# Second pass of a retention layer with a routed FFN: first tile stored in two halves, first product without unread products before it

## The chip, the cores and the metric

The kernel runs on one Trainium2 chip, on 8 NeuronCores. Each core computes one of 8 independent sequences with the same program; no core waits for another. The metric is the device time of one execution in microseconds, that of the slowest core. Granted clock means the share of TensorE's full 2.4 GHz that the chip gave it (0.5 is 1.2 GHz).

## What is computed

Per sequence: x is 4096 tokens by 1024. Layer 0 adds a retention block, then a routed feed-forward block.

```python
x = x + attn(layernorm(x))       # q,k,v: 1024/1024/2048 wide, 8 heads, decayed causal retention,
                                 # group norm, silu gate, projection 2048 -> 1024
# feed-forward part; z is the layernorm of the new x
z_sent = jnp.mean(z, axis=1)                       # mean over all tokens of the sequence
probs  = softmax(batchnorm(z_sent) @ Wr + br)      # 8 experts
idx    = argmax(probs); gate = probs[idx]
h = relu(z @ W_down[idx] + b_down[idx])            # 1024 -> 64
y = h @ W_up[idx] + b_up[idx]                      # 64 -> 1024
x = x + y * gate
```

The expert depends on the mean over all tokens, so the feed-forward part can only start once the whole first part of a sequence is done. Inputs and outputs are float32; the products are in bfloat16.

## The kernel before

The sequence is cut into 32 tiles of 128 tokens (`NT` = 32). The first pass takes the tiles through the retention block, with all weights resident in SBUF, and writes the new x of tiles 0 to 27 to a DRAM buffer. It fills the span up to about 1018 us. As it ends, the weights' space is free, and the new x comes back into it (`xs2[t]`). TensorE, ScalarE, VectorE and GpSimd then normalize tiles (`norm2`), transpose them (`ty`, evicted by `ev_y` into `zt2`) and work out the expert. GpSimd fetches that expert's weights by one indirect DMA into `we`.

The program is written by hand, one instruction stream per engine. Each stream runs in its own order and waits on semaphores (`wait_ge`), also within one engine.

The second pass is what the change touches. The tiles go in groups `HG`: (0,), (1,), then pairs (2, 3) to (30, 31).

- TensorE waits at lines 912 to 914 for `we`, for the exponentials of the router and for a free bank, and makes the bias product (line 915).
- `h_mm(g)` makes the down product of group g: 8 products of 128 columns per tile (line 926), with 64 result partitions.
- `relu(g)` on ScalarE (line 1577) turns it into `hT`.
- `y_mm(t)` makes the up product of tile t: two products of 512 columns with 68 rows (line 943), into four banks in turn (`PY`: `PA0`, `PA1`, `PO0`, `PO1`). Ahead of the first one TensorE waits four times: for `relu` (line 933) and three times for things that were done long before (lines 935 to 937).
- `y_add(t, n)` on VectorE (line 1377) adds half n of the result to `xs2[t]` in place and counts `y_add`.
- SP stores tile t once both its halves are added (lines 406, 407) and at the end waits for all stores (line 408).

TensorE's order is `h_mm(0)`, `h_mm(1)`, `keep_busy(2)`, `y_mm(0)`, `h_mm(2)`, `y_mm(1)`, `h_mm(3)`, `y_mm(2)`, two transposes, `y_mm(3)`, and so on. `keep_busy(n)` (line 877) makes n products of 512 columns into `PO0` that nobody reads. It is called ahead of the wait for `we`, too: twice with 2 between transposes and once with 14.

Of the kernel before, what the change touches and what calls it, by code (L numbers as in the profile page):

```python
# [16 lines left out]
NT = T // 128  # L17
# [69 lines left out]
def build_nc():  # L87
# [13 lines left out]
    d_out = nc.dram_tensor("out", [NT, 128, D], F32, kind="ExternalOutput").ap()  # L101
# [98 lines left out]
    def ao_of(t):  # L200
# [3 lines left out]
    xs2 = ([w_sb[:, t // 2, (t % 2) * 4:(t % 2) * 4 + 4, :].rearrange("p k n -> p (k n)").bitcast(F32)  # L204
            for t in range(24)]
           + [wp_sb[:, 2 * (t - 24):2 * (t - 24) + 2, :].rearrange("p k n -> p (k n)").bitcast(F32)
              for t in range(24, 28)]
           + [x_sb[t % 4][:] for t in range(28, 32)])
# [63 lines left out]
    def on_pe(t):  # L272
        return t < PQK or t == NT - 1
# [41 lines left out]
    with contextlib.ExitStack() as stack:  # L315
        S = {n: stack.enter_context(nc.semaphore(n)) for n in names}
# [3 lines left out]
        @block.sync  # L320
        def _(E):
            E.dma_start(out=x_sb[0][:], in_=d_x[0]).then_inc(S["x_in0"], 16)

            def store_xp(t):
                E.wait_ge(S["xadd"], 2 * t + 2)
                E.dma_start(out=d_xp[t], in_=x_sb[t % 4][:]).then_inc(S[f"xp_out{t % 4}"], 16)

            def load_x(t):
                E.wait_ge(S[f"xp_out{t % 4}"], 16 * (t // 4))
                E.wait_ge(S["zacc"], t - 3)  # L330
                E.dma_start(out=x_sb[t % 4][:], in_=d_x[t]).then_inc(S[f"x_in{t % 4}"], 16)

            def tr_z(t):
                E.wait_ge(S["z"], t + 1)
                if t >= 2:
                    E.wait_ge(S["a_mm"], A_SEQ[(11, t - 2)] + 1)
                E.dma_start_transpose(out=zT[t % 2][:].rearrange("p (k n) -> p k n", n=128), in_=z_sb[:]
                                      ).then_inc(S[f"zT{t % 2}"], 16)

            def tr_q(t):  # L340
                E.wait_ge(S["qr"], t + 1)
                if t > 0:
                    E.wait_ge(S["o_mm"], 4 * t)
                E.dma_start_transpose(out=qT[:].rearrange("p (k n) -> p k n", n=128), in_=qr[:]
                                      ).then_inc(S["qT"], 16)

            def tr_k(t):
                E.wait_ge(S["kr"], t + 1)
                if t > 0:
                    E.wait_ge(S["s_mm"], 2 * t)  # L350
                E.dma_start_transpose(out=kT[:].rearrange("p (k n) -> p k n", n=128), in_=kr[t % 2][:]
                                      ).then_inc(S["kT"], 16)

            def tr_g(t, h):
                E.wait_ge(S["gg"], 2 * t + h + 1)
                if t > 0 and h == 0:
                    E.wait_ge(S["a_mm"], A_SEQ[("p1", t - 1)] + 1)
                E.dma_start_transpose(out=ggT[:, h * 1024:(h + 1) * 1024].rearrange("p (k n) -> p k n", n=128),
                                      in_=ao[:, h * 1024:(h + 1) * 1024]).then_inc(S[f"ggT{h}"], 16)

            E.wait_ge(S["kr"], 2)
            E.dma_start(out=zacc[:], in_=d_x[4]).then_inc(S["x4c"], 16)
            E.wait_ge(S["qr"], 3)
            E.dma_start(out=tabq[:], in_=d_tabs[3, :, 0]).then_inc(S["tabq_in"], 16)
            E.wait_ge(S["kr"], 3)
            E.dma_start(out=tabk[:], in_=d_tabs[3, :, 1]).then_inc(S["tabk_in"], 16)
            for i in range(3, NT):
                if not on_pe(i):
                    tr_q(i)
                else:  # L370
                    E.wait_ge(S["qr"], i + 1)
                if i + 1 < NT:
                    E.dma_start(out=tabq[:], in_=d_tabs[i + 1, :, 0]).then_inc(S["tabq_in"], 16)
                if not on_pe(i):
                    tr_k(i)
                elif i + 1 < NT:
                    E.wait_ge(S["kr"], i + 1)
                if i + 1 < NT:
                    E.dma_start(out=tabk[:], in_=d_tabs[i + 1, :, 1]).then_inc(S["tabk_in"], 16)
                if PZ <= i + 1 < NT:  # L380
                    tr_z(i + 1)
                if i == 3:
                    store_xp(0)
                    load_x(4)
                if i - 2 < 28:
                    store_xp(i - 2)
                if i - 1 not in PG:
                    tr_g(i - 1, 0)
                    tr_g(i - 1, 1)
                if i + 2 < NT:  # L390
                    load_x(i + 2)

            for t in range(24):
                if t == 16:
                    E.wait_ge(S["ws"], 3)
                    E.dma_start_transpose(out=wtr_u.rearrange("p (k n) -> p k n", n=128), in_=ws_u
                                          ).then_inc(S["wtr"], 16)
                E.wait_ge(S["a_mm"], A_SEQ[(t // 2, NT - 1)] + 1)
                E.wait_ge(S[f"xp_out{t % 4}"], 16 * (t // 4 + 1))
                E.dma_start(out=xs2[t], in_=d_xp[t]).then_inc(S[f"xq_in{t}"], 16)  # L400
            for t in range(24, 28):
                E.wait_ge(S["a_mm"], A_SEQ[("p1", NT - 1)] + 1)
                E.wait_ge(S[f"xp_out{t % 4}"], 16 * (t // 4 + 1))
                E.dma_start(out=xs2[t], in_=d_xp[t]).then_inc(S[f"xq_in{t}"], 16)
            for t in range(NT):
                E.wait_ge(S["y_add"], 2 * t + 2)
                E.dma_start(out=d_out[t], in_=xs2[t]).then_inc(S["out_st"], 16)
            E.wait_ge(S["out_st"], 16 * NT)


        @block.gpsimd
# [186 lines left out]
        def _(E):  # L598
# [76 lines left out]
            def ty(t):  # L675
                sem, val = z2_done(t)
                E.wait_ge(S[sem], val)
                sem, val = y_bank_free(t)
                E.wait_ge(S[sem], val)
                for k in range(8):  # L680
                    tr = E.transpose(y_bank(t)[:, k * 128:(k + 1) * 128], z2[t % NZ2][:, k * 128:(k + 1) * 128],  # L681
                                     ident[:])
                tr.then_inc(S["ty_mm"], 1)
# [190 lines left out]
            def keep_busy(n):  # L874

                for _ in range(n):
                    E.matmul(PO[0][:], ident[:], wp_sb[:, 15, 0:512], start=True, stop=True)
# [40 lines left out]
            def h_mm(g):  # L918
                if g == 0:
                    E.wait_ge(S["sT"], 2 * NT)  # L920
                elif g > 1:
                    E.wait_ge(S["relu"], g - 1)
                for j, t in enumerate(HG[g]):
                    E.wait_ge(S["zt2"], t + 1)
                    for k in range(KF):
                        mm = E.matmul(PH[g % 2][0:64, j * 128:(j + 1) * 128], we[:, k * 64:(k + 1) * 64],  # L926
                                      zt2[t % NZT][:, k * 128:(k + 1) * 128], start=(k == 0), stop=(k == KF - 1))
                mm.then_inc(S["h_mm"], 1)

            def y_mm(t):  # L930
                g = HG_OF[t]
                if t == HG[g][0]:
                    E.wait_ge(S["relu"], g + 1)
                if t == 0:
                    E.wait_ge(S["hrow"], 1)
                    E.wait_ge(S["ao"], 4 * NT)
                    E.wait_ge(S["st"], 4 * (NT - 1))
                for n in range(2):
                    m = 2 * t + n
                    if m >= 4:  # L940
                        E.wait_ge(S["y_add"], m - 3)
                    j = t - HG[g][0]
                    E.matmul(PY[m % 4][:], hT[g % 4][:, j * 128:(j + 1) * 128],  # L943
                             we[0:68, W_U + n * 512:W_U + (n + 1) * 512], start=True, stop=True
                             ).then_inc(S["y_mm"], 1)

            h_mm(0)
            for g, tiles in enumerate(HG):
                if g + 1 < len(HG):
                    h_mm(g + 1)  # L950
                if g == 0:
                    keep_busy(2)
                for t in tiles:
                    y_mm(t)
                    if t == tiles[0]:
                        for u in TY_WITH.get(g, ()):
                            ty(u)
# [740 lines left out]
```

## Time and profile before

| | |
|---|---|
| Time before, median of 3 runs | 1088.8 us (1088.57 to 1090.2) |
| The profiled execution | 1089.2 us |
| Its slowest span (core 4) | 1087.6 us |
| Spans of the 8 cores | 1084.6 to 1087.6 us |
| Granted clock, mean over the span | 0.994 to 0.996 |
| TensorE products busy | 1048.1 us (96%) |
| VectorE, ScalarE, GpSimd busy | 748.2, 400.5, 249.4 us |
| Moved over HBM | 89.46 MB read, 34.93 MB written |

A span goes from the first to the last instruction of a core; the time of an execution also has what lies around it. The page shows one core, the slowest. Busy shares are averages over a program with two passes of different kind. The last two of its 40 slices, 27.2 us each, are the second pass, and what counts in it has to be read from rows of that stretch. Line numbers (L943) are those of the kernel before. An idle time in square brackets is that of the engine right before the instruction, with what ended it.

### The profile page before, as it was taken

Reading aid. Unit: us, or ns where it says so; the run is one execution under the profiler, and the core shown is the slowest. Engines: PE = TensorE matmul, PEld = TensorE weight load, DVE = VectorE, ACT = ScalarE, POOL = GpSimd, SP = SyncE. Lnnn points to the kernel's source line nnn. Section 1 sums busy time; section 2 is a strip of 40 time slices with the busy share of each in tenths; the row PEclk is TensorE's granted clock in tenths of the full one; section 3 lists DMA queues with packets and bytes.
Section 4 is the critical chain, followed back from the end, with each engine's and each line's share of the span. In section 5 each row is a group of like instructions: output and inputs, shape, how many; then the busy total and the mean of one; then the engine's idle time right before and its main releaser. Section 6 shows DMA issues by size and latency. Waiting matters only on the chain.

```text
span 1087.6 us, 20221 instructions; the slowest of 8 cores (1084.6 to 1087.6 us)
## 1 busy us (share of the span) xinstructions
PE 1048.1 (96%) x5893; PEld 542.8 (50%) x6000; DVE 748.2 (69%) x1838; ACT 400.5 (37%) x732; POOL 249.4 (23%) x364
## 2 busy tenths in 40 slices
PE   4999999999999999999999999999999999999895
PEld 3455554455444454455444554555445554555573
DVE  3346777767777877666677776766677766667685
ACT  2364433333333333333233333333323333335673
POOL 5011112333333332211212221321111111102250
PEclk9999999999999999999999999999999999999997
DMA  9999435444554444454555544434545433339688
GB/s 193 190 187 169 101 107 137 92 108 107 122 113 124 108 106 112 90 116 108 121 122 127 118 101 99 75 97 90 108 108 107 90 92 84 76 73 308 231 332 289
DMA packets 175386, 142.38 MB, mean 131 GB/s; under 512 B 147360, under 2 KB 147552, under 8 KB 173232
## 3 DMA queue, kind: packets, MB, share of 16 engines
q1 hardware_dynamic: 168448, 112.62, 41.3%
q0 software_dynamic: 6400, 28.32, 13.5%
q8 instruction: 53, 0.87, 0.3%
q14 instruction: 53, 0.43, 0.2%
q10 hardware_dynamic: 432, 0.14, 0.1%
HBM read 89.46 MB, written 34.93 MB: 114 GB/s over the span
## 4 chain that ended last, share of the span: by engine, by line
PE 92%; DMA 3%; issue 1%; DVE 1%; ACT 0%; POOL 0%; DVEq 0%; POOLq 0%; ACTq 0%
PE PA L610 59%; PE PA L627 19%; PE PO L707 3%; PE PO L721 3%; PE PO L710 2%; DMA w_sb<-wqkvg 2%; PE PS L694 1%; PE PT L681 1%; PE PT L655 1%; PE PA L926 1%; PE PA L943 1%; PE PS L926 1%; PE PA L644 1%; PE PO L943 1%; DMA wp_sb<-tbl,mask 0%
## 5 line engine op out<-in xcount | busy, mean ns | idle before, releaser
L610 PE MATMUL PA<-w_sb,zT 128*128 128x512 bf16 x2804 | 663.3, 379 | 6.7 <-ACT zT L1390 2.7
L610 PEld LDWEIGHTS PA<-w_sb,zT 128*128 128x128 bf16 x2880 | 278.7, 98 | 283.1 <-issue 3.0
L627 PE MATMUL PA<-wp_sb,aog 128*128 128x512 bf16 x939 | 210.7, 379 | 1.1
L1430 ACT ACTIVATE v_sb<-PA,dneg 128x256 bf16<-128x256 f32 x124 | 58.9, 475 | 325.7 <-PE PA L610 324.8
L627 PEld LDWEIGHTS PA<-wp_sb,aog 128*128 128x128 bf16 x960 | 93.9, 98 | 106.8
L1112 DVE TENSOR_TENSOR sT<-PS,mask 128x512 bf16<-128x512 f32 x64 | 44.2, 691 | 149.1 <-PE PS L694 148.9
L1437 ACT ACTIVATE gate<-PA 128x512 bf16<-128x512 f32 x124 | 74.1, 597 | 141.4 <-PE PA L610 141.3
L1040 DVE BATCH_NORM_STATS2 gst<-aog 128x6 f32<-128x256 bf16 x120 | 51.0, 425 | 77.0 <-ACT aog L1448 76.9
L1105 DVE SCALAR_TENSOR_TENSOR U<-U,dc,PO 128x256 bf16<-128x256 bf16 x240 | 99.4, 474 | 2.4 <-PE PO L721 2.2
L436 POOL TENSOR_TENSOR gve<-gmv,e 128x8 f32<-128x8 f32 x32 | 15.5, 485 | 259.0 <-DVE gmv L1048 259.0
L1448 ACT ACTIVATE aog<-PO 128x512 bf16<-128x512 f32 x120 | 70.9, 592 | 0.6 <-PE PO L710 0.6
L428 POOL TENSOR_SCALAR r1t<-mv 128x1 f32<-128x1 f32 x32 | 7.4, 230 | 261.7 <-DVE mv L980 261.7
L1055 DVE TENSOR_SCALAR aog<-aog,gmv,grs 128x256 bf16<-128x256 bf16 x240 | 64.2, 342 | 3.0 <-POOL grs L440 3.0
L440 POOL TENSOR_TENSOR grs<-gve,nhalf 128x8 f32<-128x8 f32 x32 | 61.6, 1926 | 6.8 <-POOL gve L436 6.6
L707 PE MATMUL PO<-v_sb,sT 128*128 128x256 bf16 x248 | 60.8, 273 | 0.8 <-DVE U L1105 0.8
L710 PE MATMUL PO<-U,qT 128*128 128x256 bf16 x248 | 60.8, 273 | 0.0
L1425 ACT ACTIVATE qn<-PA 128x512 bf16<-128x512 f32 x58 | 34.7, 598 | 69.8 <-PE PA L610 69.8
L1432 ACT ACTIVATE v_sb<-PA,dneg 128x256 bf16<-128x256 f32 x124 | 58.0, 468 | 0.0
L1425 ACT ACTIVATE kn<-PA 128x512 bf16<-128x512 f32 x58 | 34.7, 598 | 62.2 <-PE PA L610 62.2
L444 POOL TENSOR_SCALAR a2t<-mv 128x1 f32<-128x1 f32 x31 | 15.1, 487 | 175.4 <-DVE mv L1082 175.4
L1041 DVE BATCH_NORM_STATS2 gst<-aog 128x6 f32<-128x256 bf16 x120 | 49.1, 409 | 0.0
L1091 DVE SCALAR_TENSOR_TENSOR zacc<-x,a_t,zacc 128x1024 f32<-128x1024 f32 x30 | 46.4, 1547 | 3.7 <-POOL na_t L449 3.7
(278 smaller groups left out, 1097.2 us busy)
## 6 DMA issues: line engine op xcount, KB each, us to landing
x<-x SPq DMA_DIRECT2D x29, 512.0 KB, 4.1
xp<-x SPq DMA_DIRECT2D x28, 512.0 KB, 3.2
w_sb<-wqkvg POOLq DMA_DIRECT2D x12, 1024.0 KB, 40.4
w_sb<-xp SPq DMA_DIRECT2D x24, 512.0 KB, 10.2
out<-w_sb SPq DMA_DIRECT2D x24, 512.0 KB, 4.4
tabq<-tabs SPq DMA_DIRECT2D x29, 256.0 KB, 3.4
tabk<-tabs SPq DMA_DIRECT2D x29, 256.0 KB, 3.5
wp_sb<-wproj POOLq DMA_DIRECT2D x4, 1024.0 KB, 18.4
```

The costliest lines, as they stand in the source:

```text
L440: E.tensor_tensor(grs[:], gve[:], nhalf[:], ALU.pow).then_inc(S["grs"], 1)
L610: mm = E.matmul(PA[n % 3][:], zT_of(t)[:, k * 128:(k + 1) * 128], w_sb[:, nb, k, :], start=(k == 0), stop=(k == KF - 1))
L627: mm = E.matmul(PA[n % 3][:], g, wp_sb[:, vt, h * 512:(h + 1) * 512], start=(vt == 0), stop=(vt == 15))
L707: mm = E.matmul(PO[p % 2][:, hh * 256:(hh + 1) * 256], sT[:, h * 128:(h + 1) * 128], v_of(t)[:, h * 256:(h + 1) * 256], start=True, stop=( ...
L710: mm = E.matmul(PO[p % 2][:, hh * 256:(hh + 1) * 256], qT[:, h * 128:(h + 1) * 128], U[:, h * 256:(h + 1) * 256], start=False, stop=True)
L1055: last = E.tensor_scalar(o, o, gmv[:, h, 0:1], grs[:, h:h + 1], ALU.subtract, ALU.mult)
L1105: last = E.scalar_tensor_tensor(u, u, dc[:, h:h + 1], kv, ALU.mult, ALU.add)
L1425: E.activation(full[:, (nb % 2) * 512:(nb % 2 + 1) * 512], PA[n % 3][:], AF.Copy).then_inc(S["a_ev"], 1)
L1430: E.activation(v_of(t)[:, h * 256:(h + 1) * 256], PA[n % 3][:, 0:256], AF.Copy, scale=dneg[:, h:h + 1])
L1432: E.activation(v_of(t)[:, (h + 1) * 256:(h + 2) * 256], PA[n % 3][:, 256:512], AF.Copy, scale=dneg[:, h + 1:h + 2]).then_inc(S["a_ev"], 1)
L1437: E.activation(gate_of(t)[:, (nb - 8) * 512:(nb - 7) * 512], PA[n % 3][:], AF.Silu).then_inc(S["a_ev"], 1)
L1448: E.activation(ao_of(t)[:, p * 512:(p + 1) * 512], PO[p % 2][:], AF.Copy).then_inc(S["ao"], 1)
```

## The change

The first tile's store is split. SP waits for the first addition and stores columns 0 to 511, then waits for the second and stores columns 512 to 1023; tiles 1 to 31 are stored as before. The last wait counts 33 stores in place of 32. On TensorE, `keep_busy(2)` between `h_mm(1)` and `y_mm(0)` is taken out. Nothing else is changed.

```diff
--- before.py
+++ after.py
@@ -402,10 +402,14 @@
                 E.wait_ge(S["a_mm"], A_SEQ[("p1", NT - 1)] + 1)
                 E.wait_ge(S[f"xp_out{t % 4}"], 16 * (t // 4 + 1))
                 E.dma_start(out=xs2[t], in_=d_xp[t]).then_inc(S[f"xq_in{t}"], 16)
-            for t in range(NT):
+            for h in range(2):
+                s = slice(h * 512, (h + 1) * 512)
+                E.wait_ge(S["y_add"], h + 1)
+                E.dma_start(out=d_out[0][:, s], in_=xs2[0][:, s]).then_inc(S["out_st"], 16)
+            for t in range(1, NT):
                 E.wait_ge(S["y_add"], 2 * t + 2)
                 E.dma_start(out=d_out[t], in_=xs2[t]).then_inc(S["out_st"], 16)
-            E.wait_ge(S["out_st"], 16 * NT)
+            E.wait_ge(S["out_st"], 16 * (NT + 1))
 
 
         @block.gpsimd
@@ -948,8 +952,6 @@
             for g, tiles in enumerate(HG):
                 if g + 1 < len(HG):
                     h_mm(g + 1)
-                if g == 0:
-                    keep_busy(2)
                 for t in tiles:
                     y_mm(t)
                     if t == tiles[0]:
```

## Rows read from the trace of the kernel before

**Rows 1.** the page, part 4: shares of the chain that ended last, by engine

```profile
PE 92%; DMA 3%; issue 1%; DVE 1%; ACT 0%; POOL 0%; DVEq 0%; POOLq 0%; ACTq 0%
```

**Rows 2.** spans: us from first to last instruction, mean granted clock, by core

```profile
core 1: 1085.9 us, clock 0.995
core 2: 1087.5 us, clock 0.994
...
core 4: 1087.6 us, clock 0.994
```

**Rows 3.** chain in order of time, core 4 (start us, us, what)

```profile
1029.93 0.35 issue
...
1031.33 0.29 ACT qT L1577
...
1032.35 0.59 PE PA L943 x2
...
1035.50 0.54 PE PA L943 x2
...
1038.38 0.54 PE PA L943 x2
```

**Rows 4.** timeline, core 4 (start us, us, engine line op out<-in xcount [idle before <-releaser])

```profile
1030.29 0.25 PE L915 MATMUL PT<-mask,wp_sb 128*64 128x1 f32 x2 [1.02 <-DMA wp_sb<-tbl,mask]
...
1031.33 0.45 ACT L1577 ACTIVATE qT<-PA,mask 64x128 bf16<-64x128 f32 x1 [3.27 <-PE PA L926]
1031.50 0.11 PEld L877 LDWEIGHTS PO<-wp_sb,ident 128*128 128x128 bf16 x2
...
1031.73 0.38 PE L877 MATMUL PO<-wp_sb,ident 128*128 128x512 bf16 x1 [0.16 <-issue]
...
1032.35 0.59 PE L943 MATMUL PA<-wp_sb,qT 68*128 68x512 bf16 x2 [0.23 <-ACT qT L1577]
...
1032.90 1.29 DVE L1377 TENSOR_TENSOR w_sb<-PA,w_sb 128x512 f32<-128x512 f32 x2 [2.04 <-PE PA L943]
```

**Rows 5.** tile `out`, core 4, from 1070 us on (issue ns min/median/max; landing us)

```profile
L407 SPq DMA_DIRECT2D out<-x x4: 332/358/1298, 1073.8 to 1077.4; - x4
...
DMA to landing us min/median/max: 5.8/6.5/9.9
```

**Rows 6.** timeline of TensorE, core 1, 1020 to 1033.5 us

```profile
1023.89 0.37 PE L905 MATMUL PS<-mask 128*128 128x8 f32 x2 [0.88 <-DVE mask L1335]
1024.12 1.01 PE L681 MATMUL PT<-ident,qr 128*128 128x128 bf16 x8
...
1028.38 3.19 PE L877 MATMUL PO<-wp_sb,ident 128*128 128x512 bf16 x14
```

**Rows 7.** chain in order of time, core 1

```profile
1032.46 0.29 ACT qT L1577
...
1033.38 0.59 PE PA L943 x2
```

**Rows 8.** stretches, core 1 (busy us and count by engine, PEclk granted, DMA share, GB/s)

```profile
1024.00:1026.00 2.00, 2.00 (x15) 1.44 (x16) 1.32 (x6) 1.07 (x2) 0.00 (x0) 0.52 0.97 367
```

**Rows 9.** timeline of TensorE, core 5, 1020 to 1033.5 us

```profile
1023.98 0.61 PE L681 MATMUL PT<-ident,qr 128*128 128x128 bf16 x8
...
1026.62 3.19 PE L877 MATMUL PO<-wp_sb,ident 128*128 128x512 bf16 x14
```

**Rows 10.** tile `out`, core 4, from 1034 to 1045 us

```profile
L407 SPq DMA_DIRECT2D out<-w_sb x8: 332/332/338, 1034.3 to 1044.4; - x8
...
DMA to landing us min/median/max: 2.8/3.1/4.0
```

**Rows 11.** the page, part 6: DMA issues (KB each, median us to landing)

```profile
tabq<-tabs SPq DMA_DIRECT2D x29, 256.0 KB, 3.4
```

**Rows 12.** stretches, core 4

```profile
1038.00:1040.00 2.00, 2.00 (x27) 1.42 (x24) 1.74 (x4) 1.62 (x3) 1.70 (x2) 1.00 0.91 367
...
1080.00:1082.00 2.00, 0.00 (x0) 0.00 (x0) 0.00 (x0) 0.00 (x0) 0.00 (x0) 0.50 1.04 360
```

## The prediction, made before the changed kernel ran

> **What bounds the kernel now.** I read the page's chain first: TensorE carries 92% of it [rows 1], so a change counts only where it moves TensorE, or what follows TensorE's last product. The change touches the second pass, so I read the spans of the cores next, since the time is that of the slowest: core 4 with 1087.6 us, core 2 with 1087.5, core 1 with 1085.9 [rows 2]; the page's head gives 1084.6 for the shortest. Then the chain in order of time, to see what releases the first product of line 943, then the store rows, to see what the end waits for.
>
> Three stretches matter. (a) The indirect load of `we` has landed at 1029.93 and been waited for by 1030.29. The two `h_mm` groups follow, the first `relu` (line 1577) starts at 1031.33, and the first `y_mm` product starts at 1032.35 [rows 3, 4]. (b) From there TensorE runs a pair of tiles every 2.88 us (1035.50 to 1038.38) [rows 3]. (c) At the end VectorE has the last additions, the last store is issued at 1077.4, and the longest landing comes 9.9 us after its issue [rows 5]: 1077.4 + 9.9 = 1087.3, 0.3 us short of the span's end. So the last 10 us of core 4 are the stores alone.
>
> The sum is made against the profiled execution: 1089.2 us, its slowest span 1087.6, and 1.6 us around it. The median of the runs shown is 1088.8, so 0.4 us come off.
>
> **Part 1: `keep_busy(2)` is gone.** It issues two weight loads and two 512-column products. What one such product occupies comes from the run of 14 on core 1: 3.19 us less the 0.38 us of one, over 13, is 0.216 us [rows 4, 6]. So 2 x 0.216 = 0.43 us of TensorE time is removed between 1031.5 and 1031.95 (the second starts at 1031.73, plus 0.22) [rows 4].
>
> Is that time on the path? The next product needs the first `relu`, which ends at 1031.33 + 0.45 = 1031.78, and stands behind four semaphore waits (lines 933, 935 to 937). It starts at 1032.35 [rows 4]: 0.57 us after the end of `relu`, 0.40 us after the second unread product has left the array free. Which one binds? The row of the landing gives a price for a row of waits with nothing in flight on TensorE: 0.35 us from landing to the first product through three waits (lines 912 to 914) [rows 3]. Four waits at that rate are 0.35 x 4/3 = 0.47 us: 1031.78 + 0.47 = 1032.25 for a product that starts at 1032.35. The chain, too, goes back from line 943 to ScalarE's line 1577 and not to line 877 [rows 3]. On core 1, with the same two products in front, the first product comes 1033.38 - 1032.46 = 0.92 us after its `relu` starts, against 1.02 on core 4 [rows 3, 7], so a tenth of a microsecond is open without any change. The gain from the shorter queue is bounded by 0 (there are fewer instructions, so no loss by this way) and 0.43 us, all of the removed time. I take 0.05, since the row of the three waits is nearest.
>
> What covers the removed products is that wait itself. No engine reads their bank: `PO0` is overwritten by `y_mm` of tile 1. Nothing else is queued differently on TensorE.
>
> The removed products also kept TensorE busy between two idle stretches: 1.02 us before 1030.29 (the load of `we`), and the one before 1032.35, which grows from 0.23 us to about 0.8, as the removed work began at 1031.50 [rows 4]. Core 1 shows what idling can cost here. After it had waited 0.88 us for VectorE ahead of line 905 its clock fell: the stretch from 1024 to 1026 has a granted clock of 0.52, that is 1.2 GHz nearly throughout in place of 2.4 [rows 6, 8]. From its first transposes at 1024.12 to its run of 14 at 1028.38 it took 4.26 us; core 5 took 1026.62 - 1023.98 = 2.64 for the same work [rows 6, 9]. One fall costs 1.62 us of a stretch where TensorE is never idle. In the loop of the second pass a pair has 2.88 us, of which the products fill 4 x 0.216 (512 columns) and 32 x 0.054 (128 columns, a quarter), 2.6 us or nine tenths, so the price there is 1.62 x 0.9 = 1.5 us; a fall that starts in the wait before 1032.35 costs less, down to nothing.
>
> How likely is it? At line 905 all cores have the same gaps and one of eight fell. The changed place has gaps of like size (1.02 and 0.8 beside 0.88), so I give each core between 1 in 8 and 3 in 8. For three cores that end late, at least one falls with 1 - (7/8)^3 = 0.33 to 1 - (5/8)^3 = 0.76. Does a late TensorE move the end? Every store but tile 0's is issued behind it, the pairs have no slack to catch up (2.88 us of TensorE each), and the stores end the core, so it passes on nearly whole. On core 4 or 2 that is +1.5 (1087.6 + 1.5 = 1089.1). On a core of 1086.2, 1.4 us shorter than core 4, it is 1087.7, +0.1. On core 1 (1085.9) it is 1087.4 and hidden. Taken over a late core, +0.1 to +1.5, the middle 0.9.
>
> **Part 2: tile 0 in two halves.** SP gains one wait and one DMA issue. An addition takes 0.6 us start to start (two in 1.29 us from 1032.90, one being 0.69 long) [rows 4], so the first half is ready 0.6 us before the second. The issue takes 0.33 us [rows 10], is over before the second addition ends, and nothing else is in SP's queue then: 0 on the path. Behind the second wait stand the stores of tiles 1 to 31, whose own waits come 1.4 us and more later. The final wait counts one DMA more. The two halves write the same 512 KB with rows of 2 KB instead of 4 KB; at worst each takes as long as the 256 KB loads of `tabq`, 3.4 us to landing, against 2.8 to 4.0 for a whole early store [rows 10, 11]. Nobody waits for tile 0's landing but the last wait of the program, 50 us later. What would be gained is 0.6 us, if the write queue were full from tile 0 on. The rows say that it is not: the first eight stores land 2.8 to 4.0 us after issue and the DMA share is 0.91 at 1038, with 367 GB/s; by 1080 it is full (1.04, 360 GB/s) and landings take up to 9.9 [rows 5, 10, 12]. An idle spell of the queue after tile 0 swallows what tile 0 gains. I take 0 of the range 0 to 0.6.
>
> The Trainium skill's page "DMA: Bandwidth & Descriptors" (section Rules for kernel authors) speaks against splitting: two transfers of a tile's halves share the same engines and serialize, so one transfer is to be used. By that rule two `tabq`-like transfers in a row would take 6.8 us instead of 4.0, +2.8 for tile 0, still far from the end. No run here has a halved store yet.
>
> **The rivals.**
> - *Nothing moves.* The waits hide the removed products, no late core falls, tile 0's gain is swallowed. For it: the chain [rows 3], and seven of eight cores that kept 2.4 GHz through like gaps. It gives 1087.6 - 0.05 + 1.6 = 1089.15, and less 0.4 for the median 1088.75, say 1088.8.
> - *Both gains arrive.* The first product starts 0.43 us sooner and the write queue is the limit from the first byte, so the earlier half counts up to 0.6 as well: -0.43 to -1.03 us, 1087.8 to 1088.4, middle 1088.1. For it: the late stores wait on a full queue [rows 5, 12]. Against it: the first eight stores, up to 1044, still land within 4.0 us [rows 10]. The Trainium skill's "HBM Reference" (section Specifications (TRN2)) has two cores share a stack, with about 358 GB/s each when both stream; the 360 of the late row agrees [rows 12], and were it the limit throughout, the end would hang on the first byte.
> - *Slower by more than 0.2%.* The place is the start of the second pass on core 2 or 4. If the clock stays at 1.2 GHz for two such stretches instead of one, the price is 2 x 1.5 = 3.0 us: 1087.6 + 3.0 + 1.6 - 0.4 = 1091.8. It decides from 2.2 us of delay on (0.2%), one and a half falls. Against it: the fall on core 1 was over by 1028 to judge by its run of 14, 3.19 us long as on core 5 [rows 6, 9].
>
> **How the numbers follow.** The forecast is that TensorE's clock falls once on a late core in the typical run: 1088.8 + 0.9 = 1089.7. Chances: this 0.42; nothing moves 0.37; both gains 0.12; two falls 0.09. The range holds the first two and part of the third: from 1088.1 to 1088.8 + 1.5 + 0.5 for the run-to-run spread seen before (1088.6 to 1090.2) = 1090.8. About 0.2% (2.2 us) is what a measurement of this kernel can tell from no change. The largest gain, 1.03 us, is less than half of that, so faster gets 0.02, for something that no row shows. Slower gets 0.10, the two falls and a little more. The rest, 0.88, is within.
>
> **What would show it.** Right: line 943's first product still about 1.0 us after the first `relu` starts, with TensorE idle about 0.8 us before it; 1077.4 - 1032.35 = 45.1 us from that product to the last issue on cores that keep 2.4 GHz; first half of tile 0 issued near 1033.7; a granted clock below 1.00 in a two-microsecond stretch between 1030 and 1038 on one to three cores, whose last issue is up to 1.5 us later. Wrong: the first product follows `relu` by 0.7 us (then the products were in its way), or no core falls in any run, or the landing after the last issue shrinks by 0.6 us on all cores (then the half store counts).

## The result and the profile after

| | before | after |
|---|---|---|
| Median of 17 runs of each, on one chip | 1089.45 us | 1091.23 us |
| After to before, 95% interval | | 1.0018 [1.0011, 1.0024] |
| The profiled execution | 1089.2 us | 1091.58 us |
| Its slowest span | 1087.6 us (core 4) | 1090.0 us (core 6) |

The changed kernel is slower by 1.8 us, or 1.2 to 2.6 us by the interval, whose upper end lies past the 2.2 us of 0.2%. The predicted time was 1089.7 us and the range ended at 1090.8. Medians here and below are of all executions, ratios, intervals and spans only of those in which neither die of the chip ran slow, so the two can differ a little.

After, the spans of the cores (us from first to last instruction, mean granted clock); those of before are [rows 2]:

```profile
core 0: 1085.6 us, clock 0.995
core 1: 1089.4 us, clock 0.991
core 2: 1087.8 us, clock 0.995
core 3: 1085.1 us, clock 0.994
core 4: 1088.1 us, clock 0.994
core 5: 1085.2 us, clock 0.995
core 6: 1090.0 us, clock 0.993
core 7: 1085.9 us, clock 0.995
```

Cores 2 and 4 end as they did before, within 0.5 us. The two cores that stand out are 6 and 1, and they have the lowest clocks. Core 1 was no late core before (1085.9 us), and now it is the second to end.

After, core 6, the timeline from the bias product to the first addition (start us, us, engine line op, xcount, idle before and its releaser), the rows that answer to [rows 4]. Line 947 is line 943 of before, line 1579 was 1577, line 1379 was 1377:

```profile
1030.62 0.25 PE L919 MATMUL PT<-mask,wp_sb 128*64 128x1 f32 x2 [1.10 <-DMA wp_sb<-tbl,mask]
...
1031.66 0.45 ACT L1579 ACTIVATE qT<-PA,mask 64x128 bf16<-64x128 f32 x1 [3.35 <-PE PA L930]
...
1032.67 0.59 PE L947 MATMUL PA<-wp_sb,qT 68*128 68x512 bf16 x2 [0.77 <-ACT qT L1579]
...
1033.22 1.29 DVE L1379 TENSOR_TENSOR w_sb<-PA,w_sb 128x512 f32<-128x512 f32 x2 [2.04 <-PE PA L947]
```

The first product comes 1032.67 - 1031.66 = 1.01 us after the first `relu` starts, and before it was 1.02 on core 4 [rows 4]. The 0.43 us of unread products have gone, and 0.77 us of idle time stand in their place: nothing is gained.

After, core 6, in stretches (busy us and count of PE, PEld, DVE, ACT, POOL, then the granted clock, DMA share, GB/s):

```profile
1032.00:1034.00 2.00, 1.33 (x12) 0.94 (x13) 0.78 (x2) 0.47 (x2) 1.83 (x2) 0.86 0.00 0
1034.00:1036.00 2.00, 2.00 (x13) 0.99 (x12) 0.86 (x2) 0.56 (x1) 1.66 (x3) 0.50 0.60 221
1036.00:1038.00 2.00, 2.00 (x23) 1.67 (x23) 1.07 (x3) 0.25 (x1) 1.83 (x2) 0.79 0.23 80
1038.00:1040.00 2.00, 2.00 (x32) 1.57 (x30) 1.96 (x4) 1.86 (x3) 1.66 (x3) 1.00 0.60 236
```

The same view of core 1:

```profile
1032.00:1034.00 2.00, 1.44 (x7) 0.63 (x8) 0.68 (x2) 0.36 (x2) 1.83 (x2) 0.55 0.00 0
1034.00:1036.00 2.00, 2.00 (x16) 1.31 (x14) 0.61 (x2) 0.48 (x1) 1.66 (x3) 0.50 0.55 206
...
1040.00:1042.00 2.00, 2.00 (x14) 1.16 (x13) 0.73 (x2) 1.85 (x2) 1.83 (x2) 0.50 0.47 190
1042.00:1044.00 2.00, 2.00 (x28) 1.67 (x26) 1.20 (x3) 0.65 (x2) 1.45 (x2) 0.89 0.35 139
```

Both cores fall to 1.2 GHz (0.50) around the first product: core 1 at 1032.2 us, still in the idle stretch ahead of it, core 6 at 1033.4 us, 0.8 us after it. Core 6 is back at 2.4 GHz within the stretch from 1036, core 1 only within the one from 1042. Core 4 has 1.00 throughout.

The late stores show what a fall costs. After, tile `out`, core 6, from 1070 us on (issue ns min/median/max, first and last issue, then landing us), beside [rows 5]:

```profile
L411 SPq DMA_DIRECT2D out<-x x4: 332/332/332, 1075.7 to 1079.3; - x4
...
DMA to landing us min/median/max: 5.1/6.1/10.4
```

And core 1:

```profile
L411 SPq DMA_DIRECT2D out<-x x4: 332/332/333, 1078.6 to 1082.2; - x4
...
DMA to landing us min/median/max: 4.8/5.3/6.9
```

On core 6 the last issue comes 1079.3 - 1032.67 = 46.6 us after the first product, 1.5 us more than the 45.1 of before. On core 1 the first product starts at 1032.56, and it is 1082.2 - 1032.56 = 49.6 us, 4.5 more. The six cores that kept their clock in this stretch have 45.1. The delay passes to the end: 1079.3 + 10.4 = 1089.7 against a span of 1090.0. Not all that sets core 6 apart is the fall. Before, it had 9.1 us from its last issue to its end, and here it has 10.7; how much such tails vary shows below.

### The profile page after: what moved, and what is told of

Read it like the earlier page. It is cut to its first block, busy times and chain, and to the rows that moved or that the text cites. A ratio compares the mean times of both kernels' runs of the same rounds, so it can differ in the third digit from the quotient of the medians.

```text
span 1090.0 us, 20326 instructions; the slowest of 8 cores (1085.1 to 1090.0 us)
## 1 busy us (share of the span) xinstructions
PE 1054.4 (97%) x5998; PEld 543.5 (50%) x5998; DVE 747.8 (69%) x1838; ACT 400.6 (37%) x732; POOL 249.4 (23%) x364
## 4 chain that ended last, share of the span: by engine, by line
PE 93%; DMA 3%; DVE 1%; issue 1%; POOL 0%; ACT 0%; DVEq 0%; POOLq 0%; ACTq 0%
PE PA L614 59%; PE PA L631 19%; PE PO L711 3%; PE PO L725 2%; PE PO L714 2%; DMA w_sb<-wqkvg 2%; PE PS L698 1%; PE PT L685 1%; PE PT L659 1%; PE PA L930 1%; PE PA L947 1%; PE PS L930 1%; PE PO L947 1%; PE PA L648 1%; DMA wp_sb<-tbl,mask 0%
## 5 line engine op out<-in xcount | busy, mean ns | idle before, releaser
L614 PE MATMUL PA<-w_sb,zT 128*128 128x512 bf16 x2880 | 671.0, 379 | 2.7 <-ACT zT L1392 2.7
```

The costliest lines, as they stand in the source:

```text
L614: mm = E.matmul(PA[n % 3][:], zT_of(t)[:, k * 128:(k + 1) * 128], w_sb[:, nb, k, :], start=(k == 0), stop=(k == KF - 1))
```

## The experiments

The question: is the loss from the removed products, by way of the clock (theory C, the prediction's), or from the halved store (theory S), or from the order of the two together? In the expectations of `split_only`, `no_kb` and `kb17`, theory A is C and theory B is S. And how long does a fall last, and does anything short of the old products prevent it? A delay below is the time from the first product of `y_mm` to the last store issue, less the 45.1 us that every core without a fall has, in every kernel. The kernel before ran along each time, with medians of 1089.56, 1089.82, 1089.2 and 1089.27 us.

**The two parts alone.** `split_only` is the kernel before with the halves and with `keep_busy(2)`:

```diff
-            for t in range(NT):
+            for h in range(2):
+                s = slice(h * 512, (h + 1) * 512)
+                E.wait_ge(S["y_add"], h + 1)
+                E.dma_start(out=d_out[0][:, s], in_=xs2[0][:, s]).then_inc(S["out_st"], 16)
+            for t in range(1, NT):
...
-            E.wait_ge(S["out_st"], 16 * NT)
+            E.wait_ge(S["out_st"], 16 * (NT + 1))
```

> The kernel before with tile 0's store in two halves alone; keep_busy(2) stays. Theory A (the loss is the fall of TensorE's clock once the unread products are gone; the halves do nothing): ratio 1.000 to before, no core with a fall after 1030 us, first half of tile 0 issued about 1.3 us after the first y_mm product, last issue 45.08 us after that product. Theory B (the early half disturbs the write queue): ratio 1.001 to 1.002, longer landings of the last stores (over 10 us on all even cores) and a granted clock as before.

Measured: 1.0004 [0.9995, 1.0013], 1089.45 us, and no core fell in the second pass. Tile `out` of core 4, from 1033 to 1036 us:

```profile
L408 SPq DMA_DIRECT2D out<-w_sb x2: 338/338/338, 1034.2 to 1034.8; - x2
...
DMA to landing us min/median/max: 2.2/2.2/2.2
```

The halves are issued 0.6 us apart and each lands 2.2 us later, so tile 0 is complete 2.8 us after its first issue, where the first eight whole stores took 2.8 to 4.0 [rows 10]. The earlier landing changes nothing at the end that this interval shows. One sign of theory S did appear: in this profile the four even cores take 10.9 to 11.5 us from the last issue to the end, against 9.1 to 10.2 before. The other runs don't bear it out. Over the timed runs the even cores' median span is 1087.4 us against 1087.2 for the kernel before, and in `fill905_split` (below), which also has the halves, the even cores take 9.1 to 10.3 us and the ratio is 0.9995. With that pair theory S falls.

`no_kb` is the kernel before without the unread products, with the whole store:

```diff
-                if g == 0:
-                    keep_busy(2)
```

> The kernel before without keep_busy(2) between the second h_mm and the first y_mm; tile 0 stored whole. Theory A: as the changed kernel, ratio 1.0015 to 1.0025, two or more of the 8 cores with granted clock 0.5 in a stretch between 1030 and 1045 us, first product still 0.92 or 1.01 us after the first relu starts. Theory B: ratio 1.000.

Measured: 1.0011 [1.0002, 1.0020], 1090.95 us. Its spans of the five cores that fell:

```profile
core 0: 1088.5 us, clock 0.993
...
core 2: 1087.6 us, clock 0.994
core 3: 1087.8 us, clock 0.994
...
core 5: 1088.9 us, clock 0.993
...
core 7: 1087.7 us, clock 0.994
```

and core 5 in stretches:

```profile
1034.00:1036.00 2.00, 2.00 (x17) 1.59 (x16) 0.90 (x2) 0.20 (x1) 1.80 (x2) 0.50 0.11 43
1036.00:1038.00 2.00, 2.00 (x16) 1.41 (x15) 1.29 (x2) 0.36 (x1) 1.68 (x2) 0.50 0.54 219
1038.00:1040.00 2.00, 2.00 (x14) 1.28 (x13) 0.77 (x2) 0.56 (x1) 1.83 (x2) 0.50 0.68 258
1040.00:1042.00 2.00, 2.00 (x30) 1.57 (x27) 1.41 (x3) 1.64 (x2) 1.66 (x3) 0.99 0.36 139
```

The delays are 1.5 us on cores 0 and 2 and 3.1 us on cores 3, 5 and 7. The removal alone gives the falls, and a loss that its interval can't tell from that of the whole change, though its ratio lies under the 1.0015 that was expected.

**How many unread products?** `kb4` is the changed kernel with 4 ahead of the first `y_mm`:

```diff
+                if g == 0:
+                    keep_busy(4)
```

> The changed kernel with four unread products (0.86 us) between the second h_mm and the first y_mm, twice the number of the kernel before. If the four semaphore waits hide such products (theory A), the first y_mm product comes when the products leave the array or with the waits, whichever is later: 1031.5 + 4 x 0.216 = 1032.36 on the clock of core 4 before, so at most 0.1 us later than with two, and no falls: ratio 0.9995 to 1.0005. If each product is on the path, as the rival with both gains had it, the first product comes 0.43 us later than in the kernel before, 1.4 us after the first relu starts.

Measured: 1.0004 [0.9995, 1.0013], 1089.91 us, no fall in the second pass. Timeline of core 4:

```profile
1032.72 0.46 ACT L1581 ACTIVATE qT<-PA,mask 64x128 bf16<-64x128 f32 x1 [2.79 <-PE PA L930]
...
1032.89 1.04 PE L881 MATMUL PO<-wp_sb,ident 128*128 128x512 bf16 x4
...
1033.76 0.60 PE L947 MATMUL PA<-wp_sb,qT 68*128 68x512 bf16 x2
```

Here the first product comes right behind the fourth unread one (1032.89 + 4 x 0.216 = 1033.75), 1.04 us after `relu` starts. With 0, 1, 2 and 3 unread products it is 0.92 or 1.01 on each core, whichever the number, so only the fourth reaches past the waits.

`kb1` is the same with one:

```diff
+                if g == 0:
+                    keep_busy(1)
```

> The changed kernel with one unread product (0.22 us) ahead of the first y_mm, half of what the kernel before has. If the chance of a fall goes with the idle time there: fewer falls than with none, more than with two, ratio 1.0000 to 1.0012, falls in the second pass on zero to two cores. If any product at all were enough: no falls, as with two.

Measured: 1.0011 [1.0002, 1.0020], 1091.25 us. One core of eight fell in the second pass of the profiled execution, core 4, with a delay of 1.5 us:

```profile
1032.00:1034.00 2.00, 1.90 (x15) 1.46 (x16) 1.29 (x2) 0.00 (x0) 1.66 (x3) 0.63 0.00 0
1034.00:1036.00 2.00, 2.00 (x14) 0.99 (x13) 0.69 (x2) 0.56 (x1) 1.83 (x2) 0.52 0.72 262
```

One product isn't enough to keep the clock, and two nearly always are: none of the 16 profiled cores with the two products in place (before, `split_only`) fell there. In the timed runs of the kernel before beside these experiments, one core span in 888 has a mean clock of 0.991 (core 1, 1089.4 us), as low as those of the longest falls. In the changed kernel (here and in its repeat below), `no_kb`, `kb1` and `after_fill905` it is 24 of 472 with 0.991 or less. Short falls can't be counted that way, as those at 1024 us lower the mean as much.

**A fall on every core.** `force` is the changed kernel without the run of 14 ahead of the wait for `we`, which leaves TensorE idle for 4 us instead of 1:

```diff
-            keep_busy(14)
```

> The changed kernel without the 14 unread products ahead of the wait for the expert's weights either, so that TensorE idles some 4 us there. Every core should enter the second pass at 1.2 GHz. It shows how long the clock stays there once the loop of the second pass runs. Theory L (what lengthens a fall are the transposes, which fill a third of TensorE's time from tile 9 on and do not bring the clock back): falls end either before the first transposes or last 7 us and more beyond them, 3 to 10 us in all, different from core to core, spans up to 5 us longer. Theory M (any product brings it back): one length, about 3.4 us after the first product, on all cores.

Measured, one execution: 1092.87 us. The bias product on core 4:

```profile
1030.22 0.25 PE L918 MATMUL PT<-mask,wp_sb 128*64 128x1 f32 x2 [4.01 <-DMA wp_sb<-tbl,mask]
```

All eight cores fell, with delays of 2.4 to 4.5 us, 3.7 in the mean. On core 4, 1038 to 1042 us:

```profile
1038.00:1040.00 2.00, 2.00 (x15) 1.54 (x14) 1.29 (x2) 0.79 (x2) 1.79 (x2) 0.50 0.64 252
1040.00:1042.00 2.00, 2.00 (x17) 1.16 (x16) 0.87 (x2) 1.71 (x2) 1.80 (x2) 0.59 0.64 260
```

Theory M does not hold: the falls end between 1038.5 and 1043.0 us, 5.4 to 10.0 us after the first product. `force_plain` asks why the clock stays down so long while TensorE is always busy. Of the 36 products of a pair 16 are transposes, and here those of tiles 9 to 31 are made as ordinary products (their outputs are wrong):

```diff
-                    tr = E.transpose(y_bank(t)[:, k * 128:(k + 1) * 128], z2[t % NZ2][:, k * 128:(k + 1) * 128],
-                                     ident[:])
+                    if t >= N_PRE:
+                        tr = E.matmul(y_bank(t).bitcast(F32)[:, (k % 4) * 128:(k % 4 + 1) * 128],
+                                      z2[t % NZ2][:, k * 128:(k + 1) * 128], ident[:], start=True, stop=True)
```

> As the kernel with the 14 unread products taken out, and in addition the transposes of tiles 9 to 31 in the second pass are ordinary products with the identity, of the same size and at the same places (their results are wrong, so the outputs of those tiles are; nothing else changes in the order or in the waits). Theory L: the clock is back on every core by the first stretch that is full of products, no fall lasts beyond 1038 us. Theory M: the same lengths as with transposes.

Measured, one execution: 1092.46 us, all eight cores fell, delays 2.2 to 4.3 us, 2.8 in the mean. Core 4:

```profile
1038.00:1040.00 2.00, 2.00 (x27) 1.67 (x26) 1.00 (x2) 0.57 (x2) 1.83 (x2) 0.89 0.38 145
1040.00:1042.00 2.00, 2.00 (x27) 1.37 (x25) 1.96 (x4) 1.99 (x3) 1.66 (x3) 1.00 0.54 217
```

Seven of eight cores were back at 2.4 GHz by 1039.2 us, where with transposes seven of eight needed until 1039.4 to 1043.0. But that difference can't be put down to the transposes. Those of tile 9, the first that were replaced, come only at 1037.9 to 1039.5 us, and on six of the eight cores the fall had ended by then (on core 4 it ended at 1038.4 us, and the first replaced product, line 686, starts at 1039.3). What ran up to that point was the same in both kernels. Only cores 1 and 3 had replaced products in their fall, and core 1 stayed low until 1042.5. So theory L's claim that without transposes no fall lasts beyond 1038 us missed on seven cores, and whether transposes lengthen a fall is left open, as is what ends one. The Trainium skill's page "TensorE: Matmul & The Clock Gate" (section Part 4: PE-mode transpose) says that transposes don't count as busy time for the clock in the way that products do. No run here shows it either way.

**Can the idle time before be filled instead?** `kb17` keeps none ahead of `y_mm` and makes the run ahead of the wait for `we` longer:

```diff
-            keep_busy(14)
+            keep_busy(17)
```

> The changed kernel with 17 unread products in place of 14 ahead of the wait for the expert's weights, so that TensorE idles about 0.4 us there in place of 1.0, and still none ahead of the first y_mm product. Theory A: most falls in the second pass go, ratio to before 0.9995 to 1.0008, first product not later. Theory A' (only work in the last idle stretch, between h_mm and y_mm, counts): as the changed kernel, 1.0015 to 1.0025. Theory B: 1.0015 to 1.0025.

Measured: 1.0013 [1.0004, 1.0022], 1090.87 us, and no fall in the second pass of any core of the profile. The falls went as theory A had it, and the loss did not, so this kernel has another cost, taken up below. `fill905` closes the other idle stretch, ahead of line 905 [rows 6], and has 3 ahead of `y_mm`, with the whole store:

```diff
+            E.wait_ge(S["c8"], 1)
+            keep_busy(3)
             E.wait_ge(S["wrt"], 3)
...
                 if g == 0:
-                    keep_busy(2)
+                    keep_busy(3)
```

> The kernel before, tile 0 stored whole, with three unread products (0.65 us) in the 0.88 us idle stretch ahead of line 905, where TensorE waits for VectorE, and three in place of two ahead of the first y_mm. Theory A: no core falls at 1023 to 1028 us nor in the second pass, the first y_mm product stays 0.92 or 1.01 us after the first relu starts, and the cores that would have fallen at 1024 start the second pass up to 0.9 us sooner: ratio 0.9985 to 1.0000. If work in idle stretches costs by itself: above 1.000.

> The same with tile 0 stored in two halves. If the early half does nothing: the same time as with the whole store, within 0.0005. If it lengthens the last landings (in the kernel with the halves alone the four even cores took 10.9 to 11.4 us from the last issue to the end, against 9.1 to 10.2 before): 0.0005 to 0.001 above it, and again over 10.5 us on the even cores.

Measured: `fill905` 0.9997 [0.9987, 1.0006], 1089.57 us; with the halves, `fill905_split`, 0.9995 [0.9986, 1.0005], 1089.13 us. `fill905`, core 1, around the place where that core fell before:

```profile
1021.97 0.81 PE L877 MATMUL PO<-wp_sb,ident 128*128 128x512 bf16 x3
1023.00 0.36 PE L907 MATMUL PS<-mask 128*128 128x8 f32 x2 [0.23 <-DVE mask L1337]
```

The idle time is 0.23 us in place of 0.88, and no core of either profile falls before TensorE's last product. It brings nothing measurable, since the fall at 1024 us is hidden: in `split_only` four cores fell there (1, 2, 4 and 6), and their first `y_mm` product starts at 1032.85 us in the mean, against 1032.82 on the four others.

`after_fill905` is the changed kernel with those three products ahead of line 905 and none ahead of `y_mm`; `fill905_kb17` has 17 for 14 as well:

```diff
+            E.wait_ge(S["c8"], 1)
+            keep_busy(3)
...
-            keep_busy(14)
+            keep_busy(17)
```

> The changed kernel with three unread products in the idle stretch ahead of line 905 and none ahead of the first y_mm. If the falls at 1024 us are a separate matter and the missing products ahead of the first y_mm are the cause, falls in the second pass stay as in the changed kernel and the ratio is 1.0010 to 1.0020. If filling an earlier gap is enough: no falls, 0.9990 to 1.0000.

Measured: 1.0014 [1.0006, 1.0023], 1091.25 us. No fall at 1024 us, but three cores fell in the second pass, 6 and 7 with a delay of 1.5 us and core 1 with 4.5. Core 1 at its start and its end:

```profile
1032.00:1034.00 2.00, 1.32 (x7) 0.50 (x7) 0.54 (x1) 0.58 (x2) 1.83 (x2) 0.56 0.00 0
...
1042.00:1044.00 2.00, 2.00 (x26) 1.67 (x26) 1.23 (x3) 0.79 (x2) 1.68 (x2) 0.88 0.36 143
```

This run has no falls but those of the second pass, so its clocks count them: in its timed runs 23 of 96 spans have a mean clock of 0.993 or less, 24%. In `fill905` it is 0 of 72, and in `fill905_split` 0 of 88. That last kernel differs from `after_fill905` in nothing but the three products ahead of `y_mm`, so the pair shows the cause with the rest of the kernel equal: 0.9995 [0.9986, 1.0005] with them, 1.0014 [1.0006, 1.0023] without, each against the kernel before on its own chip.

The same timed runs show what a fall does to a span. In `after_fill905` the 73 spans with 0.994 or more are 1087.2 us in the mean on even cores and 1086.1 on odd ones, close to the 1086.9 and 1085.9 of the kernel before beside it; the 23 with 0.993 or less are 1089.5 and 1089.3.

> The same, with 17 in place of 14 unread products ahead of the wait for the weights. The kernel with the 17 alone had no fall in the second pass and yet 1.0013. Theory K1 (the three more products were in the way where the clock had fallen at 1024, two cores in its profile, which started the second pass late): with no such falls left the ratio is 0.9990 to 1.0003, the first y_mm at most 0.1 us later than without them. Theory K2 (something else in having no falls or in the 17 products costs time): 1.0008 to 1.0020 again.

Measured: 1.0010 [1.0000, 1.0019], 1090.84 us, without a fall before TensorE's last product on any core of its profile. So this kernel, and `kb17`, are slow for another reason than the clock.

A fall also needs the idle stretch ahead of the wait for `we`, and not only the one ahead of `y_mm`. In the three profiles with 17 products and none ahead of `y_mm` (`kb17`, `fill905_kb17` and `fill_kb17_again`, below) the first stretch is at most 0.8 us long, and none of the 24 cores fell in the second pass. In the profiles of the changed kernel, its repeat and `kb1`, with 14, the six cores that had fallen at 1024 us came late to the wait for `we`, had no idle stretch there, and none of them fell again.

**Repeats and a last pair.** What was still open was whether 17 products cost time by themselves. `changed_again` is the changed kernel, `fill_split_again` is `fill905_split`, `fill_kb17_again` is `fill905_kb17`, and `kb17_kb3` is `fill905_kb17` with 3 ahead of `y_mm` as well, so it has 3 ahead of line 905, 17 ahead of the wait for `we` and 3 ahead of `y_mm`:

```diff
+            E.wait_ge(S["c8"], 1)
+            keep_busy(3)
...
-            keep_busy(14)
+            keep_busy(17)
...
+                if g == 0:
+                    keep_busy(3)
```

> The changed kernel again, on the same chip as the three beside it: 1.0015 to 1.0020, 20 to 35% of the cores with a fall in the second pass.

> Three products ahead of line 905, 14 ahead of the wait for the weights, three ahead of the first y_mm, tile 0 in two halves (0.9995 on another chip): 0.9988 to 1.0002, no falls, even cores near 1087.0.

> As the kernel with products ahead of line 905 and 17 ahead of the wait for the weights, none ahead of the first y_mm (no fall, 1.0010 on another chip). Theory P (the 17, or the missing products ahead of the first y_mm, cost about 1 us on the even cores by themselves): 1.0006 to 1.0015 again, even cores 1088.2 or more in the median, odd ones as before. Theory C (the chip or the hour made it): 0.9990 to 1.0003.

> The same with three products ahead of the first y_mm as well, 17 staying. If it is the missing products ahead of the first y_mm that cost the even cores 1 us even without a fall: 0.9990 to 1.0002, even cores near 1087.0. If it is the 17: 1.0006 to 1.0015 as the kernel beside it, even cores near 1088.2.

| kernel | us | to before | median span, even / odd cores |
|---|---|---|---|
| before | 1089.27 | | 1086.5 / 1085.6 |
| `changed_again` | 1090.59 | 1.0014 [1.0005, 1.0022] | 1087.4 / 1086.0 |
| `fill_split_again` | 1089.48 | 0.9999 [0.9990, 1.0009] | 1086.4 / 1085.2 |
| `fill_kb17_again` | 1090.78 | 1.0015 [1.0005, 1.0024] | 1088.1 / 1085.6 |
| `kb17_kb3` | 1090.11 | 1.0009 [1.0000, 1.0018] | 1087.4 / 1085.3 |

`changed_again` repeats the loss; cores 3 and 5 fell, each with a delay of 1.5 us. `fill_kb17_again` repeats a loss of the same size without a fall, and all of it stands on the even cores (+1.6 us, odd cores 0.0). There the last stores land late. `fill905_kb17`, core 2, from 1070 us on:

```profile
L411 SPq DMA_DIRECT2D out<-x x4: 385/571/612, 1075.7 to 1078.7; - x4
...
DMA to landing us min/median/max: 5.6/6.4/10.9
```

Three products ahead of `y_mm` take off some of it at most (`kb17_kb3`, whose interval touches both no change and the 1.0015). Why three more products ahead of the wait for `we` should delay the stores of the even cores 45 us later was not found, and stays open. No version beats the kernel before: the two best, 0.9995 and 0.9997, are within their intervals of no change.

## Why the prediction was wrong

**The unread products are hidden by the waits: right.** The interval from `relu` to the first product is 0.92 or 1.01 us with none, one, two or three of them, and 1.04 with four. The gain taken was 0.05 us, and 0.00 was found.

**The halved store is worth nothing: right.** `split_only` is at 1.0004, and `fill905` against `fill905_split` 0.9997 to 0.9995. In the changed kernel the halves of tile 0 on core 6 were issued at 1034.0 and 1034.6 us and landed 2.6 us later. The Trainium skill's page "DMA: Bandwidth & Descriptors" (section Rules for kernel authors) says that two transfers to disjoint partition halves serialize. Its row is about halves by partitions, and the halves here are by columns, over all 128 partitions. With the issues 0.6 us apart and 2.2 us to each landing in `split_only`, no wait of the second for the first is seen.

**The clock falls on one core in eight to three in eight: right.** Over the five kernels with none or one product ahead of `y_mm` and 14 ahead of `we` (the changed one twice, `no_kb`, `after_fill905`, `kb1`) 13 of 40 profiled cores fell in the second pass. Over the timed runs of `after_fill905` it was 24%. The 45.1 us from first product to last issue held wherever no core fell, and the 1.5 us for one stretch at 1.2 GHz were measured at 1.5.

**What a fall costs over a late core, "+0.1 to +1.5, the middle 0.9": this is the step that failed.** One of the signs named for the forecast missed with it: the last issue was to be up to 1.5 us later, and on core 1 it was 4.5. Two things were wrong in the step.

- The length. Core 1 in the trace of before was back at 2.4 GHz for its run of 14 [rows 6, 9], and I let one such fall be the rule and gave longer ones 0.09. Of the 13 falls, 8 cost 1.5 us, 3 cost 3.1 and 2 cost 4.5, 2.3 us in the mean. The row of core 1 was taken in a place where TensorE ran through a different mix of work: all 18 falls at 1024 us, over all profiles, lasted 3.4 us, and these 13 lasted 3.4 to 10.2. And one sample of a length is no distribution.
- Which cores count. I counted three late cores, and took a fall on core 1 as hidden. A fall of 1.5 us on an early core is hidden, or nearly (cores 3 and 5 of `changed_again` ended at 1087.2 and 1087.7, and core 6, which did not fall in the second pass, at 1088.5). One of 3.1 or 4.5 us often is not: cores 3 and 7 of `no_kb` ended at 1087.8 and 1087.7, level with the latest core before, and core 5 of `no_kb` ended at 1088.9, core 1 of the changed kernel at 1089.4, and core 1 of `after_fill905` at 1089.7, all three cores with short landings and all past the 1087.6 of the latest core before. With 5 long falls in 40 core profiles, 1 - (35/40)^8 = 0.66 of the executions would have one on some core. The clocks of the timed runs tell the longest falls apart: 20 of the 59 executions of these five kernels have a core at 0.991 or less, against 1 of 111 of the kernel before. And the slowest core is an odd one in 21 of the 59, against 12 of the 111.

How far the two errors carry can be estimated from the spans of the 111 executions of the kernel before, with a fall put on each core at random, 13 times in 40. If each costs 1.5 us, the slowest core ends 0.9 us later in the mean, the prediction's own number. With the costs of the 13 falls it ends 2.0 us later, or 1.6 us if falls come to the even cores alone. So the length is the larger error, and the early cores add to it. Measured were +1.8 and +1.3 us (the changed kernel twice).

**The base.** The sum stood on 1088.8 us, the median of three runs. Over 17 runs beside the changed kernel the same kernel has 1089.45. Of the 1.5 us between 1089.7 and 1091.2 this is 0.65, and the price of the falls is 1.78 - 0.9 = 0.88. Either error alone would have left the time in the range: with this base the range ends at 1091.45, and with the measured price on the old base the time is 1090.6.

**The rivals.** "Nothing moves" and "both gains arrive" fall with `no_kb` and `split_only`. The slower rival, a clock that stays low for longer than one stretch, was the right one to name; its time of 1091.8 us is 0.6 from what was measured, and it had the smallest chance of the four. It looked to cores 2 and 4 and to exactly two stretches, where the falls came on any core and in three lengths, so part of that nearness is luck.

## What to carry to other kernels

Work that nobody reads can still hold TensorE's clock, so before it is removed as free, look at the idle stretches on both sides of it: here 0.8 to 1.5 us and 0.8 us of idle time with 1.3 us of products between them were enough on a quarter of the cores, and two products of 0.22 us in the second stretch stopped it on all 16 profiled cores. On eight cores price such an event by its longest case on any core and not by its usual case on the late ones, since the slowest core is the time. And use a split of a transfer only if something waits for its first part.

## What was not expected of the hardware

- A fall of the clock is not over once TensorE is busy without a gap: core 1 of the changed kernel had 2.00 us of products in each two-microsecond stretch from 1034 us on, and was granted 1.2 GHz until the stretch from 1042.
- Two executions can differ in the length of their falls with the same work on TensorE: the mean delay was 3.7 us in `force` and 2.8 in `force_plain`, and on six of the eight cores the fall of the latter was over before the first product in which the two differ.
- From the last issue to the end of the span the even cores take 8.7 to 11.5 us and the odd cores 7.2 to 8.3 (before, after and `split_only`), though all eight make that issue within 2.1 us of each other in the kernel before. There, core 6 from 1070 us on:

```profile
L407 SPq DMA_DIRECT2D out<-x x4: 332/332/967, 1073.8 to 1077.4; - x4
...
DMA to landing us min/median/max: 5.0/5.8/8.8
```

  and core 1:

```profile
L407 SPq DMA_DIRECT2D out<-x x4: 332/332/332, 1074.9 to 1078.5; - x4
...
DMA to landing us min/median/max: 4.9/5.9/7.1
```

- Three more unread products ahead of the wait for the expert's weights cost 0.8 to 1.6 us of the time with no fall in the second pass of any of the four profiles, nearly all of it on the even cores. The cause is open.
